# LSTM layer with residual on 8 cores: constant scales for the recurrent weights, and a new order of the start-up

### What is the reference?

```python
xW = jnp.einsum('ntd,dg->ntg', x, Wx) + b
def step(carry, xw_t):
    prev_h, prev_c = carry
    a = xw_t + prev_h @ Wh
    i = jax.nn.sigmoid(a[:, :Hdim])
    f = jax.nn.sigmoid(a[:, Hdim:2 * Hdim])
    o = jax.nn.sigmoid(a[:, 2 * Hdim:3 * Hdim])
    g = jnp.tanh(a[:, 3 * Hdim:])
    next_c = f * prev_c + i * g
    next_h = o * jnp.tanh(next_c)
    return ((next_h, next_c), next_h)
...
x = x + _L0_cond_ref(x, cond_1024, Wx, Wh, b)
```

### What was edited?

The power for Wh becomes a constant, `W_SCALE` = 2^13, and the scaled identity is 2^27. Nothing is read from Wh before it is rounded, so each piece of Wh is rounded by VectorE when it has landed (`scale_wh`), apart from the last quarter of block 1, which ScalarE rounds. That the largest value of Wh is at most 4 is tested afterwards: the four maxima are taken at other places in VectorE's list (two at the start, two in steps 19 and 20), compared in the last sweep, and counted with the agreement of the sweeps. The search for the power, with new h0 parts and a new projection of place 0, moves into the general path. The activations have a constant as their scale.

In the start-up the identity is loaded behind Wh, and its 16-bit copy is made by ScalarE ahead of its share of Wh. 3 warm-up matmuls stand in place of 20. The first products run through all eight tiles for k = 0 and then for k = 1. ScalarE casts both blocks of x, and VectorE takes the remainders of x ahead of its cast of Wx block 1. The two small matmuls and 3 matmuls of ones between products and bridge go, and the bridge has 13 in place of 8. Step 1 waits for the pieces of Wh one at a time. GpSimd does the first two operations on h0 ahead of its cast of x.

The diff, without the declarations and without what stands in the general path:

```diff
-WARM_UP = 20
-BRIDGE = (3, 8)
+WARM_UP = 3
+BRIDGE = (3, 13)
 TOP_BANK = 1
 
 H_SCALE = 2.0 ** 14
+W_SCALE = 2.0 ** 13
+W_LIMIT = 4.0
+FULL_SCALE = W_SCALE * H_SCALE
...
+WMAX_AT = (19, 20)
 W_PIECES = 2 * BLOCKS
-CUT_BY_DVE = 2
+REDO_BANK = 7
...
-FIRST_PRODUCTS = [(0, tile) for tile in range(5)] + [(1, 0), (1, 1), (1, 2), (0, 5), (1, 3), (0, 6), (1, 4), (0, 7), (1, 5), (1, 6), (1, 7)]
+FIRST_PRODUCTS = [(k, tile) for k in range(BLOCKS) for tile in range(REGIONS)]
...
-            sp.dma_start(eye_sb[:, :], eye).then_inc(s_eye_in, 16)
             for k in range(BLOCKS):
                 for part in range(2):
                     sp.dma_start(wh_raw[:, k, gate_blocks(part)], Wh[:, k, gate_blocks(part)]).then_inc(s_wh[k][part], 16)
+            sp.dma_start(eye_sb[:, :], eye).then_inc(s_eye_in, 16)
             sp.dma_start(h0_sb[:, :], h0).then_inc(s_small, 16)
...
             for k in range(BLOCKS):
                 rest_wx(k)
+            pool.wait_ge(s_small, 16)
+            nc.gpsimd.tensor_scalar(h0_scaled[:, :], h0_sb[:, :], 1.0 / W_SCALE, None, ALU.mult).then_inc(s_h0, 1)
+            pool.wait_ge(s_h0, 1)
+            nc.gpsimd.tensor_copy(h0_parts[:, 0], h0_scaled[:, :]).then_inc(s_h0, 1)
             pool.wait_ge(s_x[0], 16)
             nc.gpsimd.tensor_copy(x_hi[:, 1, places(0)], x_sb[:, places(0), 1]).then_inc(s_xhi[0][1], 1)
-
-            pool.wait_ge(s_small, 16)
-            pool.wait_ge(s_scale, 5)
-            nc.gpsimd.tensor_scalar(h0_scaled[:, :], h0_sb[:, :], w_unscale[:, 0:1], None, ALU.mult).then_inc(s_h0, 1)
-            pool.wait_ge(s_h0, 1)
-            nc.gpsimd.tensor_copy(h0_parts[:, 0], h0_scaled[:, :]).then_inc(s_h0, 1)
             pool.wait_ge(s_h0, 2)
...
-            unscale = act.alloc_register("unscale")
+            general_unscale = act.alloc_register("general_unscale")
...
-                        nc.scalar.activation(eye_scaled[:, :], eye_sb[:, :], ACT.Copy, scale=full_scale[:, 0:1]).then_inc(s_eye, 1)
+                        nc.scalar.activation(eye_scaled[:, :], eye_sb[:, :], ACT.Copy, scale=FULL_SCALE).then_inc(s_eye, 1)
...
             act.wait_ge(s_x[1], 16)
-            nc.scalar.activation(x_hi[:, 1, places(1)], x_sb[:, places(1), 1], ACT.Copy).then_inc(s_xhi[1][1], 1)
+            for k in range(BLOCKS):
+                nc.scalar.activation(x_hi[:, k, places(1)], x_sb[:, places(1), k], ACT.Copy).then_inc(s_xhi[1][k], 1)
             act.wait_ge(s_wx[1], 16)
             nc.scalar.activation(wx_hi[:, 1, gate_blocks(1)], wx_raw[:, 1, gate_blocks(1)], ACT.Copy).then_inc(s_wxhi["act"], 1)
...
             cut_coarse(7, FEW)
 
-            act.wait_ge(s_scale, 3)
-            nc.scalar.activation(wh_hi[:, 1, CUT_BY_DVE:], wh_raw[:, 1, CUT_BY_DVE:], ACT.Copy, scale=w_scale[:, 0:1]).then_inc(s_whi["act"], 1)
-            act.wait_ge(s_scale, 6)
-            act.reg_load(unscale, un_scale[0:1, 0:1].bitcast(I32))
-
-            run(MAIN[1:])
+            act.wait_ge(s_eye_in, 16)
+            nc.scalar.activation(eye_coarse[:, :], eye_sb[:, :], ACT.Copy, scale=FULL_SCALE).then_inc(s_eye_coarse, 1)
+            act.wait_ge(s_wh[1][1], 16)
+            nc.scalar.activation(wh_hi[:, 1, R_O[0]:], wh_raw[:, 1, R_O[0]:], ACT.Copy, scale=W_SCALE).then_inc(s_whi["act"], 1)
+
+            run(MAIN[1:], 1.0 / FULL_SCALE)
...
                     pe.wait_ge(s_hi[0], t)
+                    if t == 1:
+                        pe.wait_ge(s_whi["dve"], 2)
                     recur(s, IFG0, 0)
                     pe.wait_ge(s_hi[1], t)
+                    if t == 1:
+                        pe.wait_ge(s_whi["dve"], 3)
                     recur(s, IFG0, 1).then_inc(s_ifg[0], 1)
                     recur(s, IFG1, 0)
+                    if t == 1:
+                        pe.wait_ge(s_whi["dve"], 4)
                     recur(s, IFG1, 1).then_inc(s_ifg[1], 1)
                     recur(s, O, 0)
+                    if t == 1:
+                        pe.wait_ge(s_whi["act"], 1)
                     recur(s, O, 1).then_inc(s_o, 1)
...
-            coarse_copied(pe, (0, TOP_BANK), WHOLE)
-            keep_warm(BRIDGE[0])
-            pe.wait_ge(s_eye_in, 16)
-            pe.wait_ge(s_wmax, W_PIECES + 3)
-            nc.tensor.matmul(psum[0:1, TOP_BANK, 0:P], top_half(row_pow2)[:, 0:1], top_half(eye_sb)[:, 0:P], start=True, stop=True,
-                             skip_group_check=True).then_inc(s_row, 1)
-            pe.wait_ge(s_row_max, 1)
-            nc.tensor.matmul(psum[:, TOP_BANK, P:P + 1], ones[0:1, 0:P], top_half(top_pow2)[:, 0:1], start=True, stop=True,
-                             skip_group_check=True).then_inc(s_all_max, 1)
+            coarse_copied(pe, (0,), WHOLE)
             keep_warm(BRIDGE[1])
             pe.wait_ge(s_eye_coarse, 1)
             inject(MAIN[1])
             pe.wait_ge(s_zero, 5)
-            pe.wait_ge(s_whi["dve"], BLOCKS)
-            pe.wait_ge(s_whi["act"], 1)
             run(MAIN[1:])
...
                 regions = slice(part * BLOCKS, (part + 1) * BLOCKS)
-                dve.wait_ge(s_whi["dve"], BLOCKS)
+                dve.wait_ge(s_whi["dve"], 4)
                 dve.wait_ge(s_whi["act"], 1)
-                nc.vector.scalar_tensor_tensor(wh_lo[:, k, regions], wh_raw[:, k, regions], w_scale[:, 0:1], wh_hi[:, k, regions],
+                nc.vector.scalar_tensor_tensor(wh_lo[:, k, regions], wh_raw[:, k, regions], W_SCALE, wh_hi[:, k, regions],
                                                ALU.mult, ALU.subtract).then_inc(s_wlo, 1)
...
+                    if s.sweep == LAST_SWEEP and s.place == 0:
+                        dve.wait_ge(s_wmax, W_PIECES)
+                        nc.vector.tensor_scalar(small[:, DELTA_CHUNKS:], w_max_of[:, 0:W_PIECES], W_LIMIT, float(VIEWS), ALU.is_le, ALU.mult).then_inc(s_check, 1)
...
+                    if t in WMAX_AT:
+                        largest(1, WMAX_AT.index(t))
+
+            def largest(k, part):
+
+                at = BLOCKS * k + part
+                dve.wait_ge(s_wh[k][part], 16)
+                nc.vector.tensor_reduce(w_max_of[:, at:at + 1], wh_raw[:, k, gate_blocks(part)].rearrange("p r n -> p (r n)"),
+                                        AX_X, ALU.max, apply_absolute_value=True).then_inc(s_wmax, 1)
...
             dve.wait_ge(s_wx[0], 16)
             nc.vector.tensor_copy(wx_hi[:, 0], wx_raw[:, 0]).then_inc(s_wxhi["dve"], 1)
-            dve.wait_ge(s_x[1], 16)
-            nc.vector.tensor_copy(x_hi[:, 0, places(1)], x_sb[:, places(1), 0]).then_inc(s_xhi[1][0], 1)
+            rest_x(1, 0)
+            rest_x(1, 1)
             dve.wait_ge(s_wx[1], 16)
             nc.vector.tensor_copy(wx_hi[:, 1, gate_blocks(0)], wx_raw[:, 1, gate_blocks(0)]).then_inc(s_wxhi["dve"], 1)
 
-            def largest(k, part):
+            def scale_wh(k, part, regions):
 
                 dve.wait_ge(s_wh[k][part], 16)
-                at = 2 * k + part
-                nc.vector.tensor_reduce(w_max_of[:, at:at + 1], wh_raw[:, k, gate_blocks(part)].rearrange("p r n -> p (r n)"),
-                                        AX_X, ALU.max, apply_absolute_value=True).then_inc(s_wmax, 1)
+                nc.vector.tensor_scalar(wh_hi[:, k, regions], wh_raw[:, k, regions], W_SCALE, None, ALU.mult).then_inc(s_whi["dve"], 1)
 
...
-            rest_x(1, 0)
-            rest_x(1, 1)
-            largest(0, 0)
-            largest(0, 1)
-            largest(1, 0)
+            scale_wh(0, 0, gate_blocks(0))
             dve.wait_ge(s_zero, 5)
             first_c(0)
-            largest(1, 1)
-            dve.wait_ge(s_wmax, W_PIECES + 1)
-            nc.vector.tensor_reduce(w_max[:, :], w_max_of[:, :], AX_X, ALU.max).then_inc(s_wmax, 1)
-            dve.wait_ge(s_wmax, W_PIECES + 2)
-            nc.vector.tensor_scalar(row_pow2[:, :].bitcast(I32), w_max[:, :].bitcast(I32), EXPONENT, None,
-                                    ALU.bitwise_and).then_inc(s_wmax, 1)
+            largest(0, 0)
+            scale_wh(0, 1, gate_blocks(1))
             first_c(1)
-            dve.wait_ge(s_row, 1)
-            nc.vector.tensor_reduce(top_pow2[:, :], psum[0:1, TOP_BANK, 0:P], AX_X, ALU.max).then_inc(s_row_max, 1)
+            largest(0, 1)
             dve.wait_ge(s_bias, 16)
             copy_coarse(3, FEW)
-            dve.wait_ge(s_all_max, 1)
-            nc.vector.tensor_copy(w_pow2[:, :], psum[:, TOP_BANK, P:P + 1]).then_inc(s_scale, 1)
-            nc.vector.reciprocal(w_inv[:, :], psum[:, TOP_BANK, P:P + 1]).then_inc(s_scale, 1)
-            dve.wait_ge(s_scale, 2)
-            nc.vector.tensor_scalar(w_scale[:, :], w_inv[:, :], W_TOP, None, ALU.mult).then_inc(s_scale, 1)
-            nc.vector.tensor_scalar(full_scale[:, :], w_inv[:, :], W_TOP * H_SCALE, None, ALU.mult).then_inc(s_scale, 1)
-            nc.vector.tensor_scalar(w_unscale[:, :], w_pow2[:, :], 1.0 / W_TOP, None, ALU.mult).then_inc(s_scale, 1)
```

(14 more changed lines are left out.)

92 lines of the change are left out of this document (79 added, 13 removed).

### What did one profiled run look like?

One profiled execution on the slowest core, in us unless ns is written; L12 is line 12 of the kernel. 1 busy time (PEld: TensorE's weight loads), 2 busy tenths in 40 slices (PEclk: granted clock), 3 DMA queues, 4 the chain that ended last, 5 costly groups with the idle time before them and its releaser, 6 DMA issues.

```text
span 156.6 us, 6281 instructions; the slowest of 8 cores (153.9 to 156.6 us)
## 1 busy us (share of the span) xinstructions
PE 144.8 (92%) x2454; PEld 121.5 (78%) x2454; DVE 110.8 (71%) x563; ACT 91.1 (58%) x434; POOL 16.9 (11%) x33
## 2 busy tenths in 40 slices
PE   6269978989999999999999999999999999999992
PEld 2025634657878777789899999999999999999981
DVE  1139678999899887775876676576667767776686
ACT  3020768777877867765746555565565554554542
POOL 6056150000000000000000000000012122121120
PEclk9969999999999999999999999999999999999998
DMA  3899300000000000000000000000000102002010
GB/s 65 158 271 205 141 0 6 2 0 4 0 4 2 0 4 0 4 2 4 0 6 4 0 4 4 0 4 8 0 4 4 57 0 72 6 0 73 4 67 19
DMA packets 2340, 4.74 MB, mean 30 GB/s; under 512 B 512, under 2 KB 896, under 8 KB 2304
## 3 DMA queue, kind: packets, MB, share of 16 engines
q1 hardware_dynamic: 2304, 4.27, 10.4%
HBM read 3.22 MB, written 1.05 MB: 27 GB/s over the span
## 4 chain that ended last, share of the span: by engine, by line
PE 84%; DVE 8%; issue 5%; ACT 2%; DVEq 0%
PE psum L615 38%; PE psum L603 20%; PE psum L534 18%; PE psum L527 7%; DVE xw_coarse L732 2%; PE psum L558 1%; DVE prod L813 1%; DVE prod L808 1%; ACT sig_if L463 1%; ACT tanh_c L472 1%; DVE x_lo L737 1%; DVE c L818 1%; DVE h_hat L767 1%; DVE ones L725 0%; PE psum L708 0%
## 5 line engine op out<-in xcount | busy, mean ns | idle before, releaser
L615 PE MATMUL psum<-h_hat,wh_hi 128*128 128x64 f16 x848 | 53.7, 193 | 1.0 <-DVE h_hat L767 1.0
L463 ACT ACTIVATE sig_if<-psum 128x128 f32<-128x128 f32 x106 | 29.8, 281 | 32.1 <-PE psum L615 31.9
L615 PEld LDWEIGHTS psum<-h_hat,wh_hi 128*128 128x128 f16 x848 | 38.9, 97 | 2.3 <-DVE h_hat L767 1.8
L615 PE MATMUL psum<-h_hat,wh_lo 128*128 128x64 f16 x544 | 40.1, 192 | 0.0
L808 DVE TENSOR_TENSOR prod<-sig_if,c 128x64 f32<-128x64 f32 x104 | 23.2, 223 | 22.7 <-ACT sig_if L463 22.7
L603 PE MATMUL psum<-xw_hi,eye_scaled 128*128 128x192 f32 (+1 forms) x102 | 32.9, 324 | 0.7 <-ACT tanh_g L465 0.7
L472 ACT ACTIVATE tanh_c<-c 128x64 f32<-128x64 f32 x104 | 20.9, 248 | 16.4 <-DVE c L818 16.4
L615 PEld LDWEIGHTS psum<-h_hat,wh_lo 128*128 128x128 f16 x544 | 29.3, 97 | 0.0
L603 PE MATMUL psum<-xw_lo,eye_scaled 128*128 128x192 f32 (+1 forms) x102 | 27.8, 273 | 0.0
L465 ACT ACTIVATE tanh_g<-psum 128x64 f32<-128x64 f32 x106 | 24.4, 230 | 0.0
L813 DVE TENSOR_TENSOR prod<-sig_if,tanh_g 128x64 f32<-128x64 f32 x106 | 23.1, 218 | 0.0
(11 more groups left out here) (84 smaller groups left out, 169.2 us busy)
## 6 DMA issues: line engine op xcount, KB each, us to landing
wx_raw<-Wx SPq DMA_DIRECT2D x2, 512.0 KB, 8.0
x_sb<-x SPq DMA_DIRECT2D x2, 512.0 KB, 8.8
wh_raw<-Wh SPq DMA_DIRECT2D x4, 256.0 KB, 8.9
y<-y_sb SPq DMA_DIRECT2D x3, 256.0 KB, 2.7
y<-y_sb SPq DMA_DIRECT2D x1, 192.0 KB, 2.2
eye_sb<-eye SPq DMA_DIRECT2D x1, 64.0 KB, 7.2
y<-y_sb SPq DMA_DIRECT2D x1, 64.0 KB, 2.2
bias_sb<-bias SPq DMA_DIRECT2D x1, 4.0 KB, 8.1
```

The costliest lines, as they stand in the source:

```text
L463: nc.scalar.activation(sig_if[:, m].rearrange("p f c -> p (f c)"), gate_psum(s, m)[:, 0:2 * COLS], ACT.Sigmoid, scale=unscale).then_inc(s_ ...
L615: done = nc.tensor.matmul(gate_psum(s, bank)[:, at * COLS:(at + 1) * COLS], weights[:, k, r], state[:, k, first:first + COLS], start=False ...
```

### How fast was the old version?

| | us |
|---|---|
| median of 3 runs | 159.48 (159.06 to 159.84) |
| the profiled execution | 158.38 |
| its span, slowest of 8 cores | 156.6 (153.9 to 156.6) |
| PE busy | 144.8 (92%) |
| DVE busy | 110.8 (71%) |
| ACT busy | 91.1 (58%) |
| POOL busy | 16.9 (11%) |

### Did it help?

Run time went down by 2.4%.

The changed kernel takes **155.5 us** (median of 4 runs, 155.07 to 155.8) against 159.31 us before (4 runs beside it, 159.06 to 159.84). The ratio is 0.9755, with a 95% interval of 0.9719 to 0.979: 3.8 us less, where 155.8 us was forecast. The profiled execution took 155.07 us, with a span of 153.3 us, and its slowest core is core 3.

What follows compares the result with a forecast made beforehand. A start-up change was to move the end one for one: step 1 3.3 to 4.15 us earlier, taken as 3.8 less 0.1, from 158.38 to 154.7 us profiled, 155.8 us as median; range 154.7 to 157.8 us.

Steps and rivals of the forecast that it cites:

- Products: TensorE's start-up: with 3 warm-up matmuls, products start at 10.65 us without a wait, 0.44 us each at the low clock.
- First gate: ScalarE's start on tile 0, after nine products: at 13.8 or 14.7 us, where it was 16.69 us.
- late case: TensorE's clock rises only at 14.5 us, 5.1 us after resuming; tile 0 ready at 14.6 us, injection at 19.45 us.
- The casts: Start-up casts of x and Wx exchanged between ScalarE and VectorE: costs nothing, with 1.3 us of cover.
- ScalarE as next late: Start-up without the scale chain: ScalarE, 4.36 us from first gate to eye, sets the injection, 4.15 or 3.3 us earlier.
- VectorE's cover: VectorE up to step 1: last rounding of Wh done at 18.7 us, read at about 19.1 us; 0.4 us to spare.
- The lock: Port shared by VectorE and GpSimd, near the rounding of Wh block 1: bounds 0 and 0.6 us, taken as 0.1.
- Transfers, GpSimd, late maxima: Eye loaded behind Wh, h0 operations ahead of the x cast, two maxima in steps 19 and 20: hidden, except a possible 0.8 us for a late eye.
- the rival: TensorE's clock stays at 1.2 GHz through products and bridge, and step 1 is slow too: 160.1 us; chance 0.06.
- Given back: Start-up: slow products pacing ScalarE, the lock or a late eye leave a gain of 2.4 to 2.6 us, 157.0 us; chance 0.21.
- the steps from there on have the old period: Sign to look for in the new profile: after the first injection, steps take as long as before.
- my bound for later work: Work after the start: added comparison and counted columns below 0.1 us; constant sigmoid scale 0.1 us either way.

Runs made afterwards that it cites:

- before_warm3: The kernel before with 3 warm-up matmuls in place of 20, nothing else changed: 158.48 us, ratio 0.9959.
- bridge0: The changed kernel without the 13 bridge matmuls between the first products and the injection of step 1: 156.28 us, ratio 0.9819.

### Why was the prediction right, and where a step missed?

The forecast for the median was 155.8 us and the measurement 155.5. Step by step:

- **Products.** Forecast at 10.65 us behind the third warm-up and without a wait; 10.32 us on core 3, where TensorE resumed at 8.23 us, not 9.37, and then waited 0.63 us for x_hi. The slow product was taken as 0.44 us between bounds of 0.43 and 0.46; their starts are 0.427 us apart, and nine take 4.04 us with the longer first one, where the sum had 3.96.
- **First gate.** Forecast 13.8 (early) to 14.7 us (late); 14.45 us on core 3, and 12.40 to 14.45 over the cores. The nine products came at the slow pace there, so the slowest core was the late case, as the sum had assumed. That the time fits is in part luck: TensorE resumed 1.1 us earlier than the sum had it, and was still slow at 13.87 us, 5.6 us later (0.63 of them idle), where the late case had 5.1. On core 6 the granted clock is 0.50 until 15 us.
- **The casts.** Forecast at no cost with 1.3 us of cover. They cost nothing: VectorE's cast ends at 11.8 us. But the step only asked what the exchange costs. The rows of the run with the old casts show that it pays: the products there wait for VectorE's cast on all eight cores, until 11.13 us on the slowest.
- **ScalarE as next late.** Forecast 4.36 us from gate to eye, 4.27 measured, without idle time. Gate to injection is 4.71 to 4.73 us on seven of eight cores (4.92 on the eighth), where it was 6.05 to 7.03 before. The injection came 3.6 us earlier, forecast 3.3 to 4.15, taken 3.8 less 0.1. The run with all maxima late shows that this step was the true bound. Core 6 has another: its products ran slow for longest, and the injection follows the bridge without idle time, which is its 4.92.
- **VectorE's cover.** Forecast 0.4 us, thin: the last rounding ready at 18.7 us and read 0.53 us behind the start of the injection, at 19.1. It was ready at 19.16 us; by the same 0.53 us it is read near 19.7, so the cover was some 0.5 us on core 3. The lock near it was priced at 0.1 us. On core 3 it cost nothing, but on cores 2 and 7 VectorE's two operations for h take 0.76 and 0.74 us beside GpSimd's cast of x, where they take 0.35 on core 3. The last rounding there ends 0.50 and 0.45 us behind the start of the injection, which leaves next to nothing of the cover: the recurrence takes 0.76 and 0.71 us instead of 0.63, and from injection to end these two cores show the most, 134.33 and 134.30 us. Core 7 has the same span as core 3, 153.3 us.
- **Transfers, GpSimd, late maxima.** Forecast at nothing, and nothing they cost. The run with the eye first and the one with maxima in steps 2 and 3 (1.2 us more from injection to end) show both sides. One size was off: the first piece of Wh was to land up to 1.3 us earlier than at 15.11 us, and on core 3 VectorE rounds it at 11.76 us without a wait. Nothing hung on it.
- **Rivals.** A clock that is low after a wait is real: one core of before_warm3 and all eight of bridge0 show it, at 0.7 us in the second. But the rival had it low through products and bridge, and on every core it rose while the products ran; the bridge then kept it up. "Given back" happened only in small: 0.1 to 0.2 us by the lock on cores 2 and 7, and 0.2 us by slow products on core 6, where the rival had 1.1 to 1.3 us. The eye gave nothing back.
- **The step that missed** is "the steps from there on have the old period". From the injection to the end the kernel before took 133.8 to 133.9 us on every core, and the changed one 134.0 to 134.3. By 66.55 us the recurrence matmuls are 3.72 us earlier than before, and they stay so to 143.1 us; at the end it is 3.3. Nearly all of the loss lies behind one place, on VectorE, ahead of the gate products of the last step but one:

```profile
145.43 0.35 DVE L810 SCALAR_TENSOR_TENSOR delta<-h_f,h_hat 128x64 f16<-128x64 f32 x2
146.24 0.72 DVE L818 TENSOR_REDUCE delta_max<-delta 128x1 f32<-128x544 f16 x1 [0.46 <-DVE delta L810]
146.87 0.22 DVE L845 TENSOR_TENSOR prod<-sig_if,c 128x64 f32<-128x64 f32 x1
```

In the kernel before, this reduction follows the subtraction at once:

```profile
149.60 0.72 DVE L781 TENSOR_REDUCE delta_max<-delta 128x1 f32<-128x544 f16 x1
```

After the change VectorE stands still for 0.46 us ahead of it, and the gate products come late behind it. At the last sigmoid of the gates (152.31 us before, 148.94 after) 0.35 of the 3.72 us are gone, and 0.06 more go in the closing operations. So the sum of the profiled pair is 3.60 at the injection, 0.12 more in the first steps (no run shows from what), and 0.41 back at the end: 3.31 us. No row of before could have shown it; my bound for later work (0.1 us) was too small.

- **Where the number was lucky.** For the profiled run the working gave 154.7 us, and it took 155.07: 0.4 us too fast. The forecast for the median added the 1.1 us by which the median of before lay above its profiled run; for the changed kernel that distance is 0.4 us. So 155.8 came out 0.3 us too slow, with the two misses of opposite sign.

### What carries over to other kernels?

Where two paths run side by side to one instruction, price a change by the path that ends next, and expect half a change to give almost nothing: here 0.97 and 0.89 us apart, 3.8 together. Which path it is doesn't show in the name of the last releaser: every engine without a bracket from its first operation to the handover can be the bound (here ScalarE and VectorE both were so), and taking work out of one of them tells which it is. Its row of work is what to shorten next. An early start for one tile brought nothing here in the two runs that tried it, as later inputs were waited for, and work filled into a step is free only where the row behind it has idle time in front.
